# A selective-scan kernel on eight cores: two states' updates turned wholly by TensorE, with B as a diagonal

### What does this kernel compute?

```python
dbl = xm @ W_xp[i]
dt = jax.nn.softplus(dbl[..., :R] @ W_dt[i] + b_dt[i])
Bm = dbl[..., R:R + N]
Cm = dbl[..., R + N:]
A = -jnp.exp(A_log[i])
dA = jnp.exp(dt[..., None] * A)
dBx = dt[..., None] * Bm[:, :, None, :] * xm[..., None]

def step(h, inp):
    dA_t, dBx_t, C_t = inp
    h = dA_t * h + dBx_t
    y = jnp.einsum('ben,bn->be', h, C_t)
    return (h, y)
```

### What was edited?

States 1 and 12 leave `MIXED`, which becomes empty, and join `TURNED`; they are also named `DIAGONAL`. For these two, ScalarE scales the 128x128 identity by B's column, 128 columns for each of a tile's four token blocks, instead of half 1 of `dtx_T`, also 128 columns. TensorE multiplies `dtx_T` (as the weights) by that diagonal for both halves, 8 products for a state and tile, where it made 4 transposes for half 1. VectorE's product for half 0 goes. Since `unloaded` counts turned states, B's rows of the two states are no longer spread by DMA into `bc_ring`. As `dtx_T` is now read by TensorE, its overwriting also waits for the turned-back updates of two tiles before.

```diff
--- before.py
+++ after.py
@@ -22,10 +22,14 @@
 
 
 
-TURNED = (3, 6, 7, 8, 14, 15)
-
-
-MIXED = (1, 12)
+TURNED = (1, 3, 6, 7, 8, 12, 14, 15)
+
+
+
+DIAGONAL = (1, 12)
+
+
+MIXED = ()
 
 GROUP = 2
 WRING, HRING, SRING, BRING = 8, 4, 3, 3
@@ -537,8 +541,12 @@
                     pe.wait_ge(S["scaled"], OPEN + k * SUB)
                     ring_free(pe, t, n, h)
                     for b in range(SUB):
-                        last = pe.transpose(ring_bank(t, n, h)[:, b * P:(b + 1) * P],
-                                            scaled[:, (k - 1) % SRING, b, h * P:(h + 1) * P], ident[:, :])
+                        if n in DIAGONAL:
+                            last = mm(ring_bank(t, n, h)[:, b * P:(b + 1) * P], dtx_T[:, t % 2, b, h * P:(h + 1) * P],
+                                      scaled[:, (k - 1) % SRING, b, 0:P], start=True, stop=True)
+                        else:
+                            last = pe.transpose(ring_bank(t, n, h)[:, b * P:(b + 1) * P],
+                                                scaled[:, (k - 1) % SRING, b, h * P:(h + 1) * P], ident[:, :])
                     last.then_inc(S["turned_back"], 1)
 
                 def gather(t, n):
@@ -750,6 +758,7 @@
                 def turned_x(t, i):
 
                     act.wait_ge(S["scaled"], OPEN + max(t - 1, 0) * (NT + NM) * SUB)
+                    act.wait_ge(S["turned_back"], OPEN + backs_to(max(t - 2, -1), N - 1))
                     act.wait_ge(S["dtx_turned"], OPEN + t * 2 + i + 1)
                     act.copy(dtx_T[:, t % 2, 2 * i:2 * i + 2, :].rearrange("p b e -> p (b e)"),
                              turn_bank(t, i)[:, :]).then_inc(S["dtx_copied"], 1)
@@ -772,6 +781,10 @@
                             before = divmod(k - SRING - 1, NT + NM)
                             act.wait_ge(S["turned_back"], OPEN + backs_to(before[0], sorted(TURNED + MIXED)[before[1]]))
                     row = b_row(n)
+                    if n in DIAGONAL:
+                        act.mul(scaled[:, (k - 1) % SRING, b, 0:P], ident[:, :],
+                                B_T[:, t % 2, b, row:row + 1]).then_inc(S["scaled"], 1)
+                        return
                     at = slice(P if n in MIXED else 0, E)
                     act.mul(scaled[:, (k - 1) % SRING, b, at], dtx_T[:, t % 2, b, at],
                             B_T[:, t % 2, b, row:row + 1]).then_inc(S["scaled"], 1)
```

### What did one profiled run look like?

The page is one execution under the profiler, slowest core; times in us unless marked ns, Lnnn a source line. Parts: engine busy times, 40 slices in busy tenths (PEclk is TensorE's granted clock), DMA queues, the critical chain, the costliest instruction groups (busy, mean ns, idle before and its releaser), DMA issues. The chain is left out here.

```text
span 2448.3 us, 36513 instructions; the slowest of 8 cores (2429.6 to 2448.3 us)
## 1 busy us (share of the span) xinstructions
PE 2154.2 (88%) x10841; PEld 1380.0 (56%) x10841; DVE 2157.4 (88%) x2386; ACT 2091.7 (85%) x4142; POOL 1905.2 (78%) x994
## 2 busy tenths in 40 slices
PE   3899989898999899899989989778899887999999
PEld 1566666665666566666666666544666665544432
DVE  4699999999999999999999999964999997377774
ACT  2799999999999999999999999937999995566660
POOL 0599999999999999999999999963999998200000
PEclk9778999999999999999999999988999997999999
DMA  5666776776787777777767776735677763000000
GB/s 154 129 159 147 168 176 155 177 174 164 172 180 170 164 173 179 166 164 183 177 154 173 179 175 157 166 76 125 156 173 177 171 159 84 10 1 1 0 1 18
DMA packets 79842, 335.48 MB, mean 137 GB/s; under 512 B 10632, under 2 KB 12832, under 8 KB 58912
## 3 DMA queue, kind: packets, MB, share of 16 engines
q1 hardware_dynamic: 79648, 333.17, 58.4%
HBM read 290.15 MB, written 42.99 MB: 136 GB/s over the span
## 5 line engine op out<-in xcount | busy, mean ns | idle before, releaser
L1139 POOL TENSOR_TENSOR hc<-work,bc_ring 128x1024 f32<-128x1024 f32 x640 | 1504.3, 2370 | 67.4 <-DVE work L1011 61.5
L1011 DVE TENSOR_TENSOR_SCAN work<-work,kept,bank 128x512 f32<-128x512 f32 x840 | 1031.5, 1259 | 12.0 <-issue 10.0
L555 PE MATMUL bank<-ident,hc 128*128 128x128 f32 x5120 | 661.8, 280 | 111.9 <-POOL hc L1139 110.0
L555 PEld LDWEIGHTS bank<-ident,hc 128*128 128x128 f32 x5120 | 590.7, 145 | 177.9 <-POOL hc L1139 148.0
L791 ACT ACTIVATE work<-dt_s,A_s 128x512 f32<-128x512 f32 x960 | 652.1, 713 | 0.0
L776 ACT ACTIVATE scaled<-dtx_T,B_T 128x256 f32<-128x256 f32 (+1 forms) x1280 | 528.0, 475 | 0.0
L1129 POOL TENSOR_TENSOR bp<-dtx,bc_ring 128x512 f32<-128x512 f32 x320 | 411.8, 1287 | 61.6 <-DVEq L1091 49.3
L540 PEld LDWEIGHTS bank<-ident,scaled 128*128 128x128 f32 x2240 | 266.1, 144 | 262.5 <-issue 161.2
L540 PE MATMUL bank<-ident,scaled 128*128 128x128 f32 x2240 | 341.9, 281 | 59.9 <-ACT scaled L776 29.8
L1011 DVE TENSOR_TENSOR_SCAN work<-bank,kept,bp 128x512 f32<-128x512 f32 x280 | 354.1, 1265 | 0.2 <-issue 0.2
L468 PE MATMUL bank<-un,w_cv 128*128 128x512 f32 x640 | 316.0, 621 | 0.0
(11 more groups left out here) (197 smaller groups left out, 2259.4 us busy)
## 6 DMA issues: line engine op xcount, KB each, us to landing
bc_ring<-bc_rows_dram SPq DMA_DIRECT2D x158, 1024.0 KB, 7.5
bc_ring<-bc_rows_dram SPq DMA_DIRECT2D x80, 768.0 KB, 6.8
bc_rows_dram<-xp_rows SPq DMA_DIRECT2D x40, 1024.0 KB, 7.9
bc_ring<-bc_rows_dram SPq DMA_DIRECT2D x80, 512.0 KB, 5.1
XS<-in_x_dram SPq DMA_DIRECT2D x32, 256.0 KB, 7.6
work<-in_x_dram SPq DMA_DIRECT2D x2, 2048.0 KB, 19.4
XO<-in_x_dram SPq DMA_DIRECT2D x1, 2048.0 KB, 9.3
bc_ring<-in_x_dram SPq DMA_DIRECT2D x1, 2048.0 KB, 29.0
```

Source lines behind the costliest of these rows:

```text
L555: last = mm(y_bank[h][:, b * P:(b + 1) * P], hc[:, g % HRING, h, b * P:(b + 1) * P], ident[:, :], is_transpose=True, start=n == 0 and b == ...
L1011: dve.tensor_tensor_scan(slot, decay, update, kept[:, k:k + 1] if t % NJ else zero_c, ALU.mult, ALU.add).then_inc(S["scan_done"], 1)
L1139: TT(hc[:, g % HRING, :, :], work[:, g % WRING, :, :], spread_row(t, c_row(n)).rearrange("p (o c) -> p o c", o=1).to_broadcast([P, HALVES, ...
```

### How fast was the old version?

| what | value |
| --- | --- |
| median of three runs | 2463.57 us (2451.05 to 2568.59) |
| the profiled execution's own time | 2450.11 us |
| its span, slowest core | 2448.3 us (cores 2429.6 to 2448.3) |
| VectorE (DVE) busy | 2157.4 us, 88% |
| TensorE matmul (PE) busy | 2154.2 us, 88% |
| ScalarE (ACT) busy | 2091.7 us, 85% |
| GpSimd (POOL) busy | 1905.2 us, 78% |
| HBM read | 290.15 MB |

### What was expected?

It took the nearly full VectorE, GpSimd and ScalarE as the limit, with GpSimd able to return only idle time. From near 2453 us, 25 us gained less about 3 lost to TensorE gave 2431 us, range 2402 to 2464.

### Did it help?

Slower: a run takes 3.7% more time than it did.

The changed kernel takes 2557.96 us, the median of five runs, against 2463.57 us before: a ratio of 1.037, 95% interval 1.032 to 1.041, slower. The profiled execution of the changed kernel took 2557.96 us with a span of 2555.9 us on its slowest core (before: 2448.3 us). The prediction was 2431 us, 2402 to 2464, so it was wrong in size and in direction. (Executions in which one die ran at a lower clock are left out of ratios; medians hold them.)

The account below looks back on a forecast made before the run.

Parts of the forecast that it names:

- GpSimd gives back part of its idle time, 25 us gained: Scan stages: GpSimd's work unchanged, only idle time returns, 33 us plus perhaps 10 in the tail; 25 us taken.
- The 80 products: VectorE in the scan stages: 80 of 400 products of 671 ns go, 54 us over the kernel, 1.34 us a tile.
- Eight more operations a tile on TensorE at 153 ns each, 49 us: TensorE, each tile: eight more 128x128 operations, 320 in all, at 153 ns each, 49 us of busy time.
- TensorE's work of 43.9 us fits into a tile of 46.9: TensorE, each tile: its time rises from 42.7 to 43.9 us, within the 46.9 us GpSimd alone would need.
- Some of TensorE's slack turns into waits, 3 us: TensorE's in-order queue: the first half's update waits behind gathers, losing about 3 of the 25 us gained.
- the first halves behind gathers: TensorE's queue: the first half's update now waits there behind gathers; about 3 us lost to TensorE.
- The prediction's rival: Below full clock (0.96 in 130 to 680 us) TensorE limits, much of 49 us on path: about 2475 us; no own chance.
- ScalarE's load stayed: ScalarE: scalings stay at 128 columns for the two states, so load stays, with 2.3% idle in the middle stretch.
- The rival that ended slower, at 2475 us: Same rival: TensorE limits below full clock, VectorE saves nothing, about 2475 us; no chance of its own given.

### Why was the prediction wrong?

The main cause of the 3.7%: the change put 24 more instructions a tile into TensorE's in-order queue, on a loop that was as long as the tile and had 1.3 us of idle time to take them. The loop runs through TensorE from the step that turns the sums back to the next tile's second gate product (34.8 us before, 37.5 after), and then through ScalarE, 13.1 us in both, until it has copied the turned dt*x and so freed the bank for that step. The tile went from 47.85 to 50.64 us by TensorE's part alone. The edit that gave most back was one of place: the first half of state 1's update (four products) was ahead of the next tile's projection and waited 0.84 us for a scan there. Moving that half behind the projection, nothing else, brought the tile to 48.64 us and the kernel from 1.037 to 1.012 of the time before.

Point by point:

- **GpSimd gives back part of its idle time, 25 us gained.** This step failed first. It took the fullest engines for the limit: VectorE 99%, GpSimd 98.7% busy in the middle stretch. The 80 products did leave VectorE (268.6 to 216.0 us), and bought nothing: GpSimd's wait for scans rose from 61.5 to 171.3 us. The changed tile was set by the loop, whose ScalarE part is 13.1 us in every kernel that left it alone, and 12.4 us where an activation of 0.7 us was moved out of it. (That kernel still took 2547.92 us, for the clock was low in every tile of its slowest core; on a core that had full clock in most tiles these took 48.69 us, against 49.41.) The busy shares hid the loop, since before the change it took about as long as GpSimd's and VectorE's work; which of the three held the tile then is not shown.
- **Eight more operations a tile on TensorE at 153 ns each, 49 us.** The count was wrong. An f32 product with the diagonal is two instructions where a transpose is one: 32 a tile in place of 8, 960 more in the kernel, 122 us of busy time. The page before showed it: 320 convolution products stood as x640. Each instruction costs the same, 275 ns against 273 median, and its weight load is 192 ns against 141. Replacing the products by transposes, with B left out, brought 2476 us, 1.016; with the clock kept full by added zero products the same replacement took the tile from 49.39 to 47.51 us. The Trainium skill (Perfetto Trace Analysis, "Transposes") says that transposes have logic of their own that skips arithmetic; the halved count of instructions agrees with a difference between the two, and the width of it is this trace's.
- **TensorE's work of 43.9 us fits into a tile of 46.9.** The slack was in the wrong place. Of TensorE's 4.7 us idle a tile before, 3.5 lie in ScalarE's part of the loop, where it can only wait, and 1.3 in its own. The added work all falls in its own part.
- **Some of TensorE's slack turns into waits, 3 us.** The mechanism was named and its size and its place were wrong. The prediction looked at the first halves behind gathers; the cost was what stands behind the first half: the projection. With the clock kept full the move is worth 1.06 us a tile (49.39 to 48.33), 40 us over 38 tiles.
- **The clock.** The prediction's rival, that TensorE is the limit where its clock is below full, had the low clock as a given of some stretches. The change made more: the gap ahead of the turning-back step grew from about 1.1 to 2.5 us, and in five tiles of six the granted clock was at 0.50 in just the step for which VectorE waits. In the kernel before it was at 0.50 there in 5 of 21 traced tiles. Six zero products in that gap, 456 instructions more, took the tile from 50.64 to 49.39 us and the kernel to 1.027.
- **What was right.** ScalarE's load stayed, B's rows of two states left the DMA (HBM read 290.15 to 269.70 MB), and VectorE's instructions fell by 80. None of that was on the path. The rival that ended slower, at 2475 us, had the right engine, and less than a quarter of the loss.

The tile's growth adds up, in means: 1.25 us by the clock (zero products), 1.06 by the order (moved half), and 0.48 that stays when both are mended (48.33 against 47.85), together 2.79. The 0.48 is small because the kernel before has its own tiles at the low clock; against its tiles at full clock, 47.3 to 47.5 us, some 0.9 stays. The pieces depend on each other: with the move alone 2.00 us went, since the gap and with it the clock's loss shrank too. With transposes and zero products, the order as changed, the ratio was 0.996. So the doubled instructions are needed for the loss, and the order and the clock made it about three times the 0.9 us that stays without them. What stays open is why the clock falls in one tile, or on one core, and not in another at equal gaps.

### What carries over to other kernels?

Busy shares near 99% do not show what the next limit is: look for the interval that repeats to 0.01 us from tile to tile (here gate to turning-back step, 13.10 us), and ask on which side of it new work falls. Count instructions in the page against operations in the program before costing an f32 product by a transpose. An item that waits for another engine should stand in an in-order queue behind whatever other engines wait for: moving four products by one place was worth 2.5% here.

### What did the runs show of the hardware?

- A 128x128 f32 transpose is one MATMUL, an f32 product of the same shape two, each with its own weight load (192 ns against 141). The two kinds of MATMUL take much the same, 275 ns for a product's and 273 for a transpose's; in a run the products' start about 120 ns apart and the transposes' 110.
- A gap of 2.5 us on TensorE went with the granted clock at 0.50 for 3 to some 6 us in five tiles of six, and with 1.00 in the sixth. In the kernel before the clock stayed at 1.00 after a gap of 1.30 us and was at 0.50 after one of 1.02 us, so the last gap alone does not settle it. With gaps of 1.2 and 1.8 us it fell in every tile of one core and in five of twelve tiles of another, and these two cores of one program ended 65 us apart.
- Work that changes nothing can pay: 456 instructions of zero products in the gap took the kernel from 1.037 to 1.027 of the time before.
